# Layer-norm row sums of a graph-attention layer: from reductions on VectorE to running sums on ScalarE

## The edit

At 23 of the 24 stage ends DVE's two reductions (`mean` behind unit 34, `var` behind unit 44) are replaced by operations on ACT: behind unit 37 four copies of 128x64, and behind unit 47 four squares of 128x64, each with `accum_out`, which gives the sum over the row; what they write besides goes into the new buffer `unused`. POOL's squares fall away there. The last stage end keeps the old way. `MEAN_AT` and `VAR_AT` are counted in ACT's units.

```diff
--- before.py
+++ after.py
@@ -87,7 +87,9 @@
 OUT_AT = 12
 NUMER_AT = 5
 SUMS_AT = 9
-FINISH_AT = (None, 16, 18, 34, 44)
+FINISH_AT = (None, 16, 18)
+MEAN_AT = 37
+VAR_AT = 47
 Y_STEPS = 4
 Y_AT = {5: (0, 1), 6: (2, 3)}
 ROOT_AT = 62
@@ -142,6 +144,7 @@
         yb = sb("yb", [P, SJ, HF], F32)
         sq = sb("sq", [P, SJ, HF], F32)
         mean = sb("mean", [P, SJ], F32)
+        unused = sb("unused", [P, 2 * SJ, HF], F32)
         cent = [sb(f"cent{p}", [P, NT, HF], F32) for p in range(2)]
         var = sb("var", [P, NT], F32)
         rstd = sb("rstd", [P, NT], F32)
@@ -428,8 +431,9 @@
                     pool.wait_ge(stored[par], (b - par) * 16 + 32)
                 pool.tensor_tensor(rows, yb[:, :, :], mean[:, :].unsqueeze(2).broadcast_to([P, SJ, HF]),
                                    ALU.subtract).then_inc(centered, 1)
-                pool.wait_ge(centered, at(b, NS, st + 1))
-                pool.tensor_tensor(sq[:, :, :], rows, rows, ALU.mult).then_inc(squared, 1)
+                if b == B:
+                    pool.wait_ge(centered, at(b, NS, st + 1))
+                    pool.tensor_tensor(sq[:, :, :], rows, rows, ALU.mult).then_inc(squared, 1)
 
             def refine(steps, b):
 
@@ -758,6 +762,21 @@
                 nc.scalar.copy(sums[:, :, 0:D + 1], misc[:, 0:SJ * P].rearrange("p (j c) -> p j c", c=OW)[:, :, 0:D + 1]
                                ).then_inc(misc_free, 1)
 
+            def sum_rows(b, st):
+                act.wait_ge(y_steps, at(b, Y_STEPS * NS, Y_STEPS * (st + 1)))
+                for j in range(SJ):
+                    m = nc.scalar.activation(unused[:, j, :], yb[:, j, :], ACT.Copy, accum_out=mean[:, j:j + 1])
+                m.then_inc(mean_ready, 1)
+
+            def sum_squares(b, par, st):
+                buf, t0 = par if st >= 0 else 1 - par, st % NS * SJ
+                act.wait_ge(centered, at(b, NS, st + 1))
+                act.wait_ge(newton, at(b, NEWTON, 0) + (st if st >= 0 else NS - 1 - NEWTON))
+                for j in range(SJ):
+                    m = nc.scalar.activation(unused[:, SJ + j, :], cent[buf][:, t0 + j, :], ACT.Square,
+                                             accum_out=var[:, t0 + j:t0 + j + 1])
+                m.then_inc(newton, 1)
+
             for r in range(XT_ROUNDS):
                 act.wait_ge(first_full, r + 1)
                 take_xT(z[:, r, :], r).then_inc(first_taken, 1)
@@ -796,6 +815,10 @@
                         numer_out(b, st - 1)
                     if v % SV == SUMS_AT and not (first and st == 0):
                         sums_out(b, st, use(b, (OUT_PLACE_LAST if last else OUT_PLACE)[st]))
+                    if v % SV == MEAN_AT and not (first and st == 0):
+                        sum_rows(b, st - 1)
+                    if v % SV == VAR_AT and not (first and st == 0):
+                        sum_squares(b, par, st - 1)
                     if v + PREP_LAG in PREP_AT[:VALS_ROUNDS] and not last:
                         n = PREP_AT.index(v + PREP_LAG)
                         take(1 - par, n, use(b, PREP_PLACE[n]))
@@ -899,7 +922,7 @@
                     dve.wait_ge(y_steps, at(b, Y_STEPS * NS, Y_STEPS * (st + 1)))
                     nc.vector.reduce_sum(mean[:, :], yb[:, :, :], axis=AX_X).then_inc(mean_ready, 1)
                 else:
-                    dve.wait_ge(squared, at(b, NS, st + 1))
+                    dve.wait_ge(squared, 1)
                     nc.vector.reduce_sum(var[:, t0:t0 + SJ], sq[:, :, :], axis=AX_X).then_inc(newton, 1)
 
             def inverse_root(step, b):
@@ -968,7 +991,7 @@
                     dve.br(f"dve_next{b}")
 
             batches(batch)
-            for step in range(1, len(FINISH_AT)):
+            for step in range(1, 5):
                 finish(step, -1, B, use(B - 1, NS + 1))
             for step in range(SEED):
                 inverse_root(step, B - 1)
```

## The computation

```python
feats   = jnp.einsum('bnf,hfo->bhno', h, kernel)
f_self  = jnp.einsum('bnf,hfd->hbnd', h, attention_kernel)
f_other = jnp.einsum('bnf,hfd->hbdn', h, attention_kernel_2)
scores  = jnp.einsum('hbnd,hbdm->hbnm', f_self, f_other)
masked  = leaky_relu(a * scores, 0.2) / sqrt(16) + where(a == 0, -1e9, 0)
attn    = softmax(masked) * (a != 0)
out     = relu(einsum('bhnm,bhmo->bhno', attn, feats) + bias)
y = x + out                                   # (8, 1500, 64)
m = mean(y, axis=-1); v = var(y, axis=-1)
return (y - m) / sqrt(v + 1e-5)
```

## Baseline

| | |
|---|---|
| median of 3 runs | 812.71 us (812.49 to 813.79) |
| the profiled execution | 812.01 us, its span 810.3 us |
| PE busy | 754.6 us (93%) |
| DVE busy | 724.4 us (89%) |
| ACT busy | 669.0 us (83%) |
| POOL busy | 311.9 us (38%) |
| DVE masks (L886) | 694.0 us, 1152 of them |
| ACT exponentials (L794) | 622.0 us, 1152 of them |
| mean granted clock of TensorE | 0.981 |

### One profiled run, no edit

One profiled execution on the slowest core, in us unless ns is written; L12 is line 12 of the kernel. 1 busy time (PEld: TensorE's weight loads), 2 busy tenths in 40 slices (PEclk: granted clock), 3 DMA queues, 4 the chain that ended last, 5 costly groups with the idle time before them and its releaser, 6 DMA issues.

```text
span 810.3 us, 18757 instructions
## 1 busy us (share of the span) xinstructions
PE 754.6 (93%) x7260; PEld 249.5 (31%) x7260; DVE 724.4 (89%) x1337; ACT 669.0 (83%) x1293; POOL 311.9 (38%) x423
## 2 busy tenths in 40 slices
PE   4199999999999999999999999999999999999991
PEld 3033233332333333332333323333333323323330
DVE  3298999899998999899998999989999899999991
ACT  2289888888888888898888889888888988898891
POOL 3024513344425236154333444352361543442134
PEclk9699999999999999999999999999999999999996
DMA  9898696358992698856984679726878569744000
GB/s 257 183 258 182 207 220 166 123 100 243 244 221 60 163 182 236 201 117 203 164 202 149 118 230 262 211 62 117 224 228 216 91 190 169 213 153 71 4 21 21
DMA packets 195726, 135.39 MB, mean 167 GB/s; under 512 B 177488, under 2 KB 177488, under 8 KB 195632
## 3 DMA queue, kind: packets, MB, share of 16 engines
q1 hardware_dynamic: 192800, 131.65, 66.0%
q10 hardware_dynamic: 2832, 2.49, 1.8%
HBM read 87.79 MB, written 9.36 MB: 120 GB/s over the span
## 4 chain that ended last, share of the span: by engine, by line
PE 74%; DVE 18%; issue 4%; ACT 1%; DMA 1%; POOL 1%; ACTq 1%; POOLq 0%; DVEq 0%
PE z L563 36%; PE numer L600 31%; DVE z L886 15%; PE misc L498 3%; PE misc L538 2%; PE misc L504 1%; DMA w_val<-in_L_gnn_kernel 1%; PE misc L491 1%; ACT probs L794 1%; PE z L498 1%; DVE norm L826 1%; DVE mean L900 0%; ACTq L714 0%; ACT proj L728 0%; POOLq L110 0%
## 5 line engine op out<-in xcount | busy, mean ns | idle before, releaser
L886 DVE SCALAR_TENSOR_TENSOR z<-z,maskT 128x512 f32<-128x512 f32 (+1 forms) x1152 | 694.0, 675 | 50.6 <-PE z L563 49.6
L794 ACT ACTIVATE probs<-z 128x512 f32<-128x512 f32 (+1 forms) x1152 | 622.0, 592 | 107.4 <-PE z L563 88.7
L563 PE MATMUL z<-self_st,other_st 64*128 64x512 f16 (+1 forms) x2304 | 403.5, 379 | 25.4 <-issue 17.4
L600 PE MATMUL numer<-probs,vals 128*32 128x256 f32 (+1 forms) x4608 | 356.7, 385 | 0.6
L563 PEld LDWEIGHTS z<-self_st,other_st 64*128 64x128 f16 x2304 | 112.7, 93 | 339.2 <-ACT probs L794 207.8
L372 POOL TENSOR_SCALAR mask<-edges 128x1500 int16<-128x1500 f32 x96 | 138.4, 1441 | 43.1 <-DMA edges<-in_adj 36.2
L600 PEld LDWEIGHTS numer<-probs,vals 128*32 128x32 f32 x4608 | 93.6, 108 | 155.6 <-ACT probs L794 86.8
L406 POOL TENSOR_TENSOR sums<-sums,rden 128x256 f32<-128x256 f32 x24 | 14.9, 620 | 284.1 <-DVE rden L897 284.1
L425 POOL TENSOR_SCALAR mean<-mean 128x4 f32<-128x4 f32 x24 | 5.4, 226 | 126.9 <-DVE mean L900 126.9
L397 POOL TENSOR_TENSOR part<-proj,part 128x512 f16<-128x512 f32 x21 | 23.8, 1160 | 0.0
L498 PE MATMUL misc<-xT,w_proj 128*128 128x512 f32 (+1 forms) x56 | 23.7, 525 | 0.0
(11 more groups left out here) (64 smaller groups left out, 197.2 us busy)
## 6 DMA issues: line engine op xcount, KB each, us to landing
edges<-in_adj SPq DMA_DIRECT2D x88, 750.0 KB, 6.3
parts_dram<-part SPq DMA_DIRECT2D x14, 384.0 KB, 4.4
self_st<-parts_dram SPq DMA_DIRECT2D x56, 96.0 KB, 3.3
other_st<-parts_dram SPq DMA_DIRECT2D x56, 96.0 KB, 4.1
edges<-in_adj SPq DMA_DIRECT2D x8, 468.8 KB
x_sb<-in_x SPq DMA_DIRECT2D x8, 352.0 KB
out<-cent SPq DMA_DIRECT2D x8, 352.0 KB
maskT<-mask SPq DMA_TRANSPOSE x96, 4.3
```

The source lines that it names most:

```text
L563: return nc.tensor.matmul(z[:, v % BUFS, 0:WIDTH[st]], other_st[par][rows, h // RG, c * P:(c + 1) * P], self_st[par][rows, h // RG, st * W ...
L600: m = nc.tensor.matmul(numer[h * OW:(h + 1) * OW, cols], vals[par][:, c, h, :], probs[:, g % PROBS, h, cols], start=c == 0 and half == 0, ...
L794: nc.scalar.activation(slot, bank, ACT.Exp, scale=LOW).then_inc(expd, 1)
L886: nc.vector.scalar_tensor_tensor(bank, bank, FLOOR, maskT[(par + st) % 2][:, c, 0:WIDTH[st]], ALU.max, ALU.mult).then_inc(masked, 1)
```

## Expected

DVE was taken to bound two of a batch's three stages, not the one where PE prepares the next batch. DVE-bound stages came out even and preparing stages lost 5.6 us: 812.7 + 5.6 = 818 us, range 803 to 832.

## Timing with the edit

The kernel needs nearly the same time, 0.49% less.

The changed kernel takes 809.03 us (808.23 to 809.50) against 812.71 us: a ratio of 0.9951, 95% interval 0.9939 to 0.9963. It is faster by 0.5%; 818 us had been forecast, the other way.

A forecast was written before the change was run, and what follows sets the result against it.

The forecast's parts named there:

- Only the 16 in DVE-bound stages lie on the path: Stage ends in DVE-bound stages: taking two row sums of 0.41 us each from DVE saves 13 us at most.
- seven that fall into the preparing stages: Stage ends in stages where PE prepares the next batch: row sums paid from DVE's idle time, so removing them gives nothing.
- I lean to the dear end: ACT's four operations of 64 columns: 0.14 us each plus a write-out of nothing to 0.19 us; 0.55 to 1.3 us.
- the first burst joins 1.2 us of copies and squares per group: Preparing stage: with 0.3 us idle on ACT, a loss of 0.8 us a batch, 7 x 0.8 = 5.6 us.
- these stages come out even: DVE-bound stages: a 1.3 us burst on ACT leaves about 0.4 us of delay, eating the 0.41 us saved.
- The rival, 803 us: Write-out free, 0.55 us bursts hidden; most of 13 us kept, less some 3 us in preparing stages; faster 0.33.
- were off the path: POOL's squares at the stage ends: claimed to lie off the path; no size given.

## Review

### Why the prediction was wrong

The main cause of the outcome: DVE's sums were worth 12.95 us (with all row sums left out the kernel took 799.94 us, the kernel before beside it 812.89), and ACT gives back 9.1 of them, because of the instructions that read the running sums out. With ACT's copies and squares in place but without the read-outs the kernel took 799.99 us. What is left is 809.03 us, 3.7 us under the kernel before. The forecast was 818 us: it took the gain for eaten up in the stages bound by DVE, and added a loss of 5.6 us in the stages in which PE and ACT also prepare the next batch (the first of each batch, called preparing).

Some words for what follows: a unit is one mask on DVE and one exponential on ACT, and a stage has 48 of them; the four operations of ACT that stand together, behind unit 37 for the mean and behind unit 47 for the squares, are a burst; the banks are the six buffers of `z`, and PE can fill one again when ACT has read it.

- **"Only the 16 in DVE-bound stages lie on the path: 16 x 0.82 = 13 us at most."** The total came out right by luck: each sum was priced too high, and those in the other stages were left out. A reduction shows as 0.41 us, but takes 0.33 us from one mask to the next, since neighbours overlap; in the second and third stages both sums are worth 0.65 to 0.68 us a stage. And the "seven that fall into the preparing stages" do not "give nothing". They are six, since the last batch prepares nothing; its first stage gained 0.64 us when both sums went, like the stages bound by DVE. In the six the mean's sum did stand in DVE's idle time (the wait for PE grew from 0.45 to 0.78 us when it went), but the sum of squares ten units later stood between masks without a wait, and its 0.33 us was saved. Without any sums these stages were 0.26 us shorter each.
- **The burst: "0.55 to 1.3 us; I lean to the dear end."** It took 0.95 us, the middle. The copy was estimated at 0.14 us and was 0.15; the read-out, bounded by 0 and 0.19, lasts 0.19 us alone but overlaps, and holds the next operation back by 0.09 us.
- **"In a preparing stage the first burst joins 1.2 us of copies and squares per group, with 0.3 us idle: I take 0.8 us a batch, 7 x 0.8 = 5.6 us."** This step failed most. The burst fell into a group with one copy of 0.57 us, not 1.2 us, and made DVE wait 0.68 us instead of 0.36: 0.32 us. The squares' sum saved in the same stage pays for that. The six preparing stages came out 0.6 us shorter in all, where 0.8 us more for each had been forecast. With both bursts ten units earlier the mean's does stand among copies and squares of 1.2 us, and there it made DVE wait 0.50 us longer.
- **"A 1.3 us burst should leave about 0.4 us of delay, which eats the 0.41 us saved: these stages come out even."** For the third stage this is what happened (+0.04 us each, against -0.68 without sums on ACT). In the second stage half was kept (-0.31 against -0.67). A delay of 0.4 us per burst was not the mechanism, though. With the mean's sum alone moved, the burst behind unit 37 cost nothing in the second stage: the six banks cover 0.95 us when ACT is otherwise on time. The burst behind unit 47 costs 0.34 us in the second stage and 0.40 us in the third, because it has not been caught up when ACT must copy `numer` (0.58 us) and the sums (0.40 us) in units 5 and 9 of the next stage; with the bursts ten units earlier nothing is lost in units 0 to 12. In the third stage another 0.29 us goes in units 44 to 47, of which the mean's burst alone made 0.14 us. The way from ACT to DVE leads over PE: over the whole kernel PE waits 8.2 us for ACT's exponentials, against 1.7 us before the change and 1.7 us without the read-outs.
- **The rival, 803 us, "the write-out is free, bursts of 0.55 us vanish in ACT's idle time".** The second half is shown: bursts of 0.59 us do all but vanish, and the kernel then takes 799.99 us. The write-out is not free.
- **POOL's squares "were off the path".** Shown: with the sums left out, the squares put back changed 799.94 us to 800.01.

In sum, 818.3 us was forecast as 812.7 + 5.6 for the preparing stages + 0 for the others; from the first mask to the last the measured parts are -0.6 for the six preparing stages, -0.8 for the first stage of the last batch, -2.8 and +0.3 for the second and third stages, and +0.4 for the first stage of the first batch, which holds none of the sums and is as much longer with no sums at all: 3.5 us less in all.

That a delay of ACT costs only what the banks do not cover also bounds what placing can do: with both bursts ten units earlier the kernel took 808.87 us, since the loss at the start of the second stage went and a loss of 0.5 us between the copies of the preparing stage came. Why the third stage then still lost 0.60 us, and why it loses 0.29 us in its last units as changed, was seen and not isolated.

### What to carry to other kernels

In a ring of buffers, the cost of a burst on an engine with some idle time is not its length times its number: up to a length that the buffers cover it is free or nearly so (here 0.59 us), and of what was added above it more than half was lost here (bursts of 0.95 us: 9.0 us of the 15.7 us added), where the engine has other work close behind; in one place, without such work, 0.95 us too was free. Before moving a reduction to an engine's running sum, look in the timeline for an instruction that reads the sum out, count it once for each sum, and ask which copies stand behind the place. And price what is taken away by the distance from neighbour to neighbour in the timeline, not by the mean of its own row, at each place: the same 0.33 us was worth nothing in front of a wait and, ten units later, all of it.

### What the runs showed of the hardware

A running sum on ACT shows as two instructions in these traces. The read-out of [128, 1] lasts 0.19 us, as long as the start of an operation that a line through 272 columns in 397 ns and 512 in 580 ns gives; behind its own operation and in front of the next it adds 0.09 us. The Trainium skill, in "ScalarE: Activation LUTs", section "What it computes", says that an ACTIVATE can give an accumulator output. In this case's trace an operation of 64 columns with it takes 0.24 us of a burst, and without it 0.15.

Squares on POOL of 0.61 us, 23 times, beside DVE's masks cost nothing that can be measured (800.01 us with them, 799.94 us without). The masks read one operand from PSUM and one from SBUF. The Trainium skill, in "GPSIMD Engine Reference", section "Key points", tells of contention between the two engines for DVE instructions in a two-port mode or with two SBUF inputs; a mask has one, and the runs agree in so far that no contention showed.
